# Cross-attention pair on eight cores: score products of 50 rows in pairs, inverse sums through VectorE's 32x32 turns, biases added on GpSimd

## The diff under test

Layer 0: the bias no longer enters by a product; `tva` is two tiles of two chunks, and GpSimd adds both bias rows. The low part of `ctx` goes from VectorE to GpSimd, the high parts of `x` and `y` from GpSimd to ScalarE. Layer 1: each score product has 50 rows (three parts of 16 and two rows of the maxima), and the even and odd heads of a pair stand on rows 0 to 49 and 64 to 113; the stacks are filled by DMA alone. The maxima products have 64 rows and 512 columns. The values are turned, weighed and turned back on VectorE. The output bias is added to the residual on GpSimd. The calls of all engines and the use of the banks have a new order, and each bank has its own list of uses.

```diff
-            mm(o, mean_64[:], cb_hl[:], start=True, stop=False)
...
+            def add_bias(b, h):
+                part = ta[:, b % 2, 2 * h:2 * h + 2].rearrange("p k (w c) -> p k w c", w=2)[:, :, :, 0:P]
+                tt(part, part, bias_row[:].rearrange("p (w c) -> p w c", w=2).unsqueeze(1).broadcast_to([P, 2, 2, P]), ALU.add
+                   ).then_inc(sem["ta_biased"], 1)
...
-                last = mm(tile(name), kstack[:, b % 2, 2 * p + odd], qstack[:, b % 2, p], start=True, stop=not masked)
+                names = [f"st{b}{2 * p + odd}" for odd in range(2)]
+                for name in names:
+                    wait_bank(pe, name)
+                for odd, name in enumerate(names):
+                    r = slice(64 * odd, 64 * odd + ROWS)
+                    last = mm(tile(name), ks[r, p, b % 2], qs[r, b % 2, p], start=True, stop=not masked)
...
-                    for i, name in enumerate(names):
-                        p = c % 2 * 2 + i
-                        r = slice(32 * p, 32 * p + 32)
-                        last = mm(tile(name)[:, 2 * P * half:2 * P * (half + 1)], qh[r, b % 2, c // 2 * 2 + half],
-                                  kph[r, b % 2], start=half == 0, stop=half == 1 and not masked)
+                for odd, name in enumerate(names):
+                    r = slice(64 * odd, 64 * odd + 64)
+                    last = mm(tile(name), qh[r, b % 2, g], kph[r, b % 2], start=True, stop=not masked)
...
-            def turn_sums(b, odd):
-                for g in range(G):
-                    last = nc.tensor.transpose(tile(f"dn{b}{odd}")[:, bass.ts(g, P)], sides[:, odd, bass.ts(g, P)], ident)
-            def spread_inverse(b):
-                for g in range(G):
-                    last = nc.tensor.transpose(tile(f"rep{b}")[:, bass.ts(g, P)], at[:, bass.ts(g, P)], ident)
-            def weigh_out(b, piece):
-                tt(at[:, c], sides[:, 0, c], tile(f"rep{b}")[:, c], ALU.mult).then_inc(at_done, 1)
+            def turn_values(b, h):
+                nc.vector.transpose(turned[:].rearrange("x i c -> x (i c)"), tile(f"o{b}{h}")).then_inc(sem["turned_done"], 1)
+                nc.vector.reciprocal(sum_inv[:], turned[:, :, HD]).then_inc(sem["inv_done"], 1)
+                tt(weighed[:], turned[:, :, 0:HD], sum_inv[:].unsqueeze(2).broadcast_to([P, 4 * G, HD]), ALU.mult
+                   ).then_inc(sem["weighed_done"], 1)
+                nc.vector.transpose(at[:, 2 * h:2 * h + 2].rearrange("x g (i l) -> x i g l", i=4),
+                                    weighed[:].rearrange("x (i g) d -> x i (g d)", i=4)).then_inc(sem["at_done"], 1)
...
-                    mm(tile(f"wo{b}"), mean_64[:], bo_hl, start=False, stop=False)
+            def residual(b):
+                tt(x2[:, :, b], x2[:, :, b], bo_cols.unsqueeze(2).broadcast_to([P, KC, P]), ALU.add
+                   ).then_inc(sem["residual_done"], 1)
...
-            def place_k(b):
-                for p, src in enumerate((kph, kph, kpl)):
-                    cp(kstack[r, j, 2 * p:2 * p + 2], src[r, j].bitcast(F32)).then_inc(k_placed, 1)
-            def place_q(b):
-                for p, src in ((0, qh), (2, qh), (1, ql)):
-                    cp(qstack[r, j, p], src[r, j].bitcast(F32)).then_inc(q_placed, 1)
```

More of the change, by code:

```diff
@@ L43, with bank_plan, build_xattn @@
 ONE = P
[L44 to L50, removed]
-C_ID = 0
[L54 to L74, removed]
[4 rows of a table removed]
-)
-ATTEND_USES = (
[7 rows of a table removed]
-)
[L91 to L98, removed]
-    return plan
-def build_xattn(nc, x, ctx, xT, ctxT, mask, w0, b_t, Wq, Wkv, Wo, end_rows, consts, out):
+A0 = P + 1
+TW = 2 * A0
+BW = P + 1
+W0_V = P
+W0_ALL = 3 * P
+C_ID = 0
+C_HEADS = C_ID + P
+C_BQ = C_HEADS + HP
+C_BO = C_BQ + G
+C_BK = C_BO + KC
+C_BV = C_BK + 1
+C_B0 = C_BV + 1
+C_BT = C_B0 + 1
+C_ALL = C_BT + 1
+ROWS = 3 * HD + 2
+SLOTS = (
[14 rows of a table added]
+)
+def bank_plan(slots):
+    plan = {}
+    for at, uses in enumerate(slots):
+        former = None
+        for name in uses:
+            plan[name] = (at, former)
+            former = name
+    return plan
+PLAN = bank_plan(SLOTS)
+def build_xattn(nc, x, ctx, xT, ctxT, mask, w0, Wq, Wkv, Wo, end_rows, consts, out):
     es = ExitStack()
@@ new lines, in stack_q @@
+            def stack_q(b, part):
+                if part == 0:
+                    wait(sp, "st_ps", b - 2, 2 * HP - 1)
+                wait(sp, "ql_done" if part == 1 else "qh_done", b // 2, G - 1)
+                src = ql if part == 1 else qh
+                for odd in range(2):
+                    r = 64 * odd + HD * part
+                    sp.dma_start(qs[r:r + HD, b % 2].rearrange("d p g l -> d p (g l)").bitcast(F32),
+                                 src[64 * odd:64 * odd + 64, b % 2].rearrange("r g l -> r (g l)").bitcast(F32)
+                                 ).then_inc(qstack_in[b], 16)
@@ L436, in _ @@
         def _(pool):
-            one_col = one.broadcast_to([P, N])
-            multiply = nc.gpsimd.tensor_tensor
+            tt = nc.gpsimd.tensor_tensor
             def ones():
@@ L481, in spread_k, with ctx_low @@
+            def ctx_low(u):
+                wait(pool, "eth_done", u)
+                tt(etl[:], et[:], eth[:].bitcast(F32), ALU.subtract).then_inc(sem["etl_done"], 1)
             def spread_k(u):
@@ L610, in energy @@
                 mm(o, high, zh[:, b % 2], start=True, stop=False)
[L611 to L624 removed]
+                if n == 0:
+                    wait(pe, "y_split", b)
@@ new lines, in energy, with attend @@
+                mm(o, low, zh[:, b % 2], start=False, stop=False)
+                if n == 0:
+                    wait(pe, "zl_done", b)
+                mm(o, high, zl[:, b % 2], start=False, stop=True).then_inc(sem["en_ps"], 1)
+            def attend(b):
+                wait(pe, "rowinv_done", b)
+                wait(pe, "tv_done", b)
+                for h in range(2):
+                    name = f"b{b}{h}"
+                    wait_bank(pe, name)
+                    for half in range(2):
+                        o = tile(name)[:, half * 256:half * 256 + BW]
+                        for n in range(KC):
+                            last = mm(o, att[:, b % 2, n, bass.ts(2 * h + half, P)], ta[:, b % 2, n, 0:BW],
+                                      start=n == 0, stop=n == KC - 1)
@@ L625, in attend, with context_project @@
                 last.then_inc(sem["b_ps"], 1)
-            def context_project(name, w, done):
-                wait_bank(pe, name)
-                o = tile(name)[:, 0:2 * P]
+            def context_project(o, w, u, done):
                 for k in range(KC):
                     mm(o, wkv_h[:, w, k], eth[:, k], start=k == 0, stop=False)
-                    mm(o, wkv_h[:, w, k], etl[:, k], start=False, stop=False)
-                    last = mm(o, wkv_l[:, w, k], eth[:, k], start=False, stop=k == KC - 1)
+                if w == 0:
+                    wait(pe, "etl_done", u)
+                    if u == 0:
+                        pe.wait_ge(wkv_ready, 1)
+                for k in range(KC):
+                    mm(o, wkv_l[:, w, k], eth[:, k], start=False, stop=False)
+                for k in range(KC):
+                    last = mm(o, wkv_h[:, w, k], etl[:, k], start=False, stop=k == KC - 1)
@@ L654, in q_project @@
                 if g == 0:
-                    wait(pe, "x2l_done", 2 * u + 1)
+                    wait(pe, "x2h_done", 2 * u + 1)
                     if u == 0:
@@ L661, in q_project @@
                     mm(o, wq_h[:, k, g], x2h[:, k], start=k == 0, stop=False)
-                    mm(o, wq_h[:, k, g], x2l[:, k], start=False, stop=False)
-                    last = mm(o, wq_l[:, k, g], x2h[:, k], start=False, stop=k == KC - 1)
-                last.then_inc(sem["q_ps"], 1)
-            def max_scores(b, c, masked):
-                wait(pe, "qh_done", b // 2, c // 2 * 2 + 1)
-                if c == 0:
-                    wait(pe, "kb_done", b // 2)
-                names = [f"mx{b}{2 * c + i}" for i in range(2)]
+                    mm(o, wq_l[:, k, g], x2h[:, k], start=False, stop=False)
@@ L673, in max_scores @@
+                if g == 0:
+                    wait(pe, "x2l_done", 2 * u + 1)
+                for k in range(KC):
+                    last = mm(o, wq_h[:, k, g], x2l[:, k], start=False, stop=k == KC - 1)
+                last.then_inc(sem["q_ps"], 1)
+            def max_scores(b, g, masked):
+                wait(pe, "qh_done", b // 2, g)
+                if g == 0:
+                    wait(pe, "kp_done", b // 2)
+                names = [f"mx{b}{2 * g + odd}" for odd in range(2)]
                 for name in names:
@@ L712, in values @@
-            def values(b, odd):
-                name = f"o{b}{odd}"
-                wait(pe, "v2_done", b, 1)
-                wait(pe, "prob_done", b, HP * odd + HP - 1)
-                wait_bank(pe, name)
-                for p in range(HP):
```

(175 more changed lines are left out.)

1024 lines of the change are left out of this document (402 added, 622 removed), and 25 rows, old and new, of tables (ATTEND_USES, PROJECT_USES, SLOTS).

## The computation

```python
# layer 0, for each batch element: x, y (ctx) are 128 x 512
x_q = einsum('oc,bcn->bno', w_qk, y); x_k = einsum('oc,bcn->bon', w_qk, x)
x_v = einsum('oc,bcn->bon', w_v, x) + b_v
attention = softmax(einsum('bnc,bcm->bnm', x_q, x_k))          # 512 x 512
attention = attention / (1e-07 + attention.sum(axis=1, keepdims=True))
x_r = einsum('bcn,bnm->bcm', x_v, attention)
x = x + relu(einsum('oc,bcn->bon', w_t, x - x_r) + b_t)
# layer 1: 32 query heads of 16, 8 key-value heads, 128 x 128 scores
q = x @ Wq + bq; k = ctx @ Wk + bk; v = ctx @ Wv + bv
scores = q k^T / 4 + mask; out = softmax(scores) @ v
x = out @ Wo + bo + x
return (x - mean) * rsqrt(var + 1e-06) * gamma + beta
```

## Baseline

| | before |
|---|---|
| time, median of 3 (lowest to highest) | 135.17 us (134.54 to 135.29) |
| span of the profiled execution, slowest core | 133.3 us |
| TensorE busy | 109.9 us (82%), 699 products |
| VectorE busy | 89.9 us (67%), 187 |
| ScalarE busy | 65.5 us (49%), 141 |
| GpSimd busy | 50.9 us (38%), 46 |
| chain that ended last | TensorE 54%, VectorE 24%, issue 8%, DMA 5%, ScalarE 5% |
| granted TensorE clock, mean of the slowest core | 0.963 |

### One profiled run, no edit

One profiled execution on the slowest core, in us unless ns is written; L12 is line 12 of the kernel. 1 busy time (PEld: TensorE's weight loads), 2 busy tenths in 40 slices (PEclk: granted clock), 3 DMA queues, 4 the chain that ended last, 5 costly groups with the idle time before them and its releaser, 6 DMA issues.

```text
span 133.3 us, 2100 instructions; the slowest of 8 cores (129.8 to 133.3 us)
## 1 busy us (share of the span) xinstructions
PE 109.9 (82%) x699; PEld 83.9 (63%) x699; DVE 89.9 (67%) x187; ACT 65.5 (49%) x141; POOL 50.9 (38%) x46
## 2 busy tenths in 40 slices
PE   0229994999979988899999999999789898999900
PEld 0127964899957877799884977764656424357800
DVE  0216973799999999999795195698995751212580
ACT  4107863960589725540576629423111965962300
POOL 8920029999959920060009132200030400030910
PEclk9999999999999999999999999999959959999995
DMA  4689999997000331950000100042691023000013
GB/s 110 145 230 298 294 290 267 291 283 273 4 2 2 79 86 38 207 127 15 0 0 10 39 0 5 22 99 59 170 208 30 2 73 135 1 33 9 10 37 125
DMA packets 8382, 13.69 MB, mean 103 GB/s; under 512 B 1200, under 2 KB 4656, under 8 KB 8112
## 3 DMA queue, kind: packets, MB, share of 16 engines
q1 hardware_dynamic: 8368, 13.51, 36.9%
HBM read 8.26 MB, written 1.05 MB: 70 GB/s over the span
## 4 chain that ended last, share of the span: by engine, by line
PE 54%; DVE 24%; issue 8%; DMA 5%; ACT 5%; SPq 1%; DVEq 0%
PE banks L719 7%; PE banks L623 6%; DVE maxima L1345 5%; DMA cst<-in_constants 5%; PE banks L707 5%; DVE kstack L1327 3%; PE banks L679 3%; PE banks L610 3%; PE banks L612 2%; PE banks L611 2%; DVE ta L1294 2%; PE banks L764 2%; PE banks L661 2%; PE banks L728 2%; PE banks L765 2%
## 5 line engine op out<-in xcount | busy, mean ns | idle before, releaser
L1038 ACT ACTIVATE prob<-banks 128x512 f32<-128x512 f32 x32 | 17.2, 604 | 9.1 <-PE banks L707 9.1
L1345 DVE TENSOR_REDUCE maxima<-banks 128x4 f32<-128x512 f32 x32 | 20.2, 682 | 2.1 <-PE banks L679 1.9
L512 POOL TENSOR_TENSOR atl<-at,ath 128x128 fp32r<-128x128 f32 (+1 forms) x7 | 5.6, 812 | 34.7 <-ACT ath L1061 34.7
L623 PE MATMUL banks<-ta,att 128*128 128x130 f32 x128 | 15.3, 276 | 0.0
L623 PEld LDWEIGHTS banks<-ta,att 128*128 128x128 f32 x128 | 14.8, 190 | 0.5 <-POOL ta L478 0.2
L1275 DVE TENSOR_REDUCE negmax<-banks 128x1 f32<-128x512 f32 x16 | 10.8, 689 | 3.4 <-PE banks L612 3.2
L973 ACT ACTIVATE att<-banks,negmax 128x512 f32<-128x512 f32 x16 | 10.9, 690 | 3.8 <-DVE negmax L1275 3.8
L707 PE MATMUL banks<-qstack,kstack 128*128 128x512 f32 x32 | 12.1, 449 | 0.7 <-ACT rows L1065 0.5
L661 PE MATMUL banks<-x2h,wq_h 128*128 128x256 f32 x32 | 9.5, 298 | 0.2 <-DVE x2l L1303 0.2
L719 PE MATMUL banks<-prob,v 128*32 128x512 f32 x64 | 9.3, 684 | 0.3 <-issue 0.3
L679 PE MATMUL banks<-kph,qh 32*128 32x256 f32 x64 | 7.8, 325 | 1.8 <-ACT qh L1028 0.9
(11 more groups left out here) (151 smaller groups left out, 292.1 us busy)
## 6 DMA issues: line engine op xcount, KB each, us to landing
qstack<-qh SPq DMA_DIRECT2D x12, 128.0 KB, 2.4
xs<-in_x SPq DMA_DIRECT2D x4, 256.0 KB, 6.8
ys<-in_ctx SPq DMA_DIRECT2D x4, 256.0 KB, 9.3
et<-in_ctx_turned SPq DMA_DIRECT2D x2, 512.0 KB, 8.9
x<-in_x_turned SPq DMA_DIRECT2D x2, 512.0 KB, 11.5
rows<-in_Wq SPq DMA_DIRECT2D x1, 1024.0 KB, 14.9
prob<-in_Wo SPq DMA_DIRECT2D x1, 1024.0 KB, 8.9
end_b<-in_end_rows SPq DMA_DIRECT2D x1, 768.0 KB, 7.5
```

Source lines behind the costliest of these rows:

```text
L623: last = mm(o, att[:, b % 2, n, bass.ts(2 * h + half, P)], ta[:, b % 2, n, 0:BW], start=n == 0, stop=n == KC - 1)
L1038: activation(prob[:, 2 * p + odd], tile(f"st{b}{kv}"), exp_f).then_inc(sem["prob_done"], 1)
L1345: red(maxima[:, b % 2, 0, :, p, g:g + 2].rearrange("x o g -> x g o"), tile(f"mx{b}{t}").rearrange("x (g o s) -> x g o s", g=2, o=2), AX.X, ...
```

## Timing with the edit

Run time went down by 15.0%.

The changed kernel takes 115.03 us (median of 4 runs, 114.57 to 115.70) against 134.91 us for the kernel before (median of 4 runs, one more than above, 134.54 to 135.29): ratio 0.850, 95% interval 0.847 to 0.854. The experiments ran on other chips: the kernel before takes 134.3 us on that of the first four, 135.6 us on that of the next four and 136.1 us on that of the last, so differences between times of different chips are uncertain by about 1 us, and the ratios are the safer numbers.

What follows compares the result with a forecast made beforehand. TensorE was taken to bound the middle, with VectorE as full from 50 to 60 us. 9 us from TensorE, 2 from VectorE's casts and 1 in the last batch made 12 us less: 123 us, range 116 to 134.

Steps and rivals of the forecast that it cites:

- the sum's account of waits: Gains outside TensorE's work: 2 us from earlier first scores of a pair, 1 us in the last batch.
- What goes from TensorE, 11.4 us: TensorE products removed by the change, at the prices in the chain of waits: 11.4 us in all.
- bias products 3.4: Ahead of the value projection: 16 bias products of 258 columns go, 0.21 us each, 3.4 us.
- turns of the sums and inverses 7.1: On TensorE: 48 turns of the sums and their inverses go, four in 0.59 us, 7.1 us.
- output bias 0.9: Output bias products on TensorE go: about four times the 0.23 us of a 512-column product, 0.9 us.
- The price of the score products: The 32 score products priced as before, 0.23 us each, as no row showed two 50-row products side by side.
- The merged row of four in 0.43 us: Four 32-row products of 256 columns, in pairs on different rows, take 0.43 us, read as one column after another.
- 80% of it comes off the end: Some 80% of the 11.4 us lies where TensorE sets the pace, so 9 us comes off.
- 2 us from VectorE's casts: VectorE loses 4.7 us of casts into the stacks, so a pair's first scores start sooner; counted as 2 us.
- The order of calls, priced at nothing: The new order had no gain in the sum; it appeared only as a risk of products waiting.
- 1 us for the shorter chain of the values: The last batch loses a copy, two turns and a spread for one VectorE sequence: 1 us.
- The strongest way to the other side: Products wait for GpSimd and VectorE, gaps spread the 0.83 clock: 138 us; slower by over 0.5% given 0.16.

Runs made afterwards that it cites:

- the first four: Changed kernel with score products over 128 rows, 114.70 us; 48 idle turns, 117.75; maxima products halved, 116.65; all removed products put back, 119.35.
- the next four: Kernel before with stacks by DMA alone, ratio 1.014; new load order, 137.07 us; both, 1.013. Changed kernel with late value projections moved back, 122.57 us.
- the last: Changed kernel with 48 idle turns placed in the chain of each value block, VectorE waiting for them twice: 132.09 us.

## Afterwards

### Why the prediction was right in direction and short by 8 us

It forecast 123 us, 12 less than before, as 9 us of TensorE work, 2 us at VectorE and 1 us at the end; the time was 115.03, 19.9 less. The main cause of the measured outcome is when TensorE's products can run, not how many there are: with every removed product put back as idle work the changed kernel took 119.35 us, 15.6 us less than the kernel before, although it had 701 products to 699. That it is not their number is shown by this run; that it is their timing follows by exclusion and from single steps, the largest of which cost 7.5 us when taken back. The step that failed is the sum's account of waits: it gave all that is not TensorE work 3 us, and the new order of calls nothing.

- **What goes from TensorE, 11.4 us** (bias products 3.4, turns of the sums and inverses 7.1, output bias 0.9). The total was close and the parts were not: the starts of the products give 3.0 for the value projection without its bias, 5.9 for the turns and 1.8 for the output bias, 10.7 in all. The 0.21 us for a bias product was read at 14 us, just behind the core's first products of 512 columns, which take 0.43 us each (0.23 from 17 us on); at 55 us the same bias products and their neighbours start 0.12 us apart. The price of the score products was wrong: the forecast kept 0.23 us each and took 32-row products as evidence that nothing runs side by side. In the kernel before a score product took 0.34 us from start to start, and the two 32-row products of a pair started 3 ns apart already. The merged row of four in 0.43 us hid it, though their pairs also followed only every 0.22 us, so that row could not settle the matter. With the 50-row pairs score products fell from 11.0 to 6.5 us; run over 128 rows in the changed kernel they took 9.0, so 2.5 us of this are the pairing. The Trainium skill, in "TensorEngine Tiling (Array Packing)", Key Properties, has tiles on different rows work independently; the starts 3 ns apart agree.
- **80% of it comes off the end.** At the end this was too high: put back in the changed kernel, 9.1 us of TensorE's time cost 4.3 us, 47%, and the score products run over 128 rows, 2.5 us longer on TensorE, left the time at 114.70 us. But it was not far off where the clock was kept: the median span of such cores rose by 6.6 us (110.4 to 117.0) with all products back and by 1.4 us with the score products alone. The difference is the clock: the changed kernel's slowest core had 6.8 us of it at half, after gaps that the products put back filled. The forecast saw a fall of the clock only in a slower kernel.
- **2 us from VectorE's casts.** Wrong in the kernel before: with the casts alone taken from it and done by DMA, its ratio was 1.014 (1.005 to 1.023). VectorE had 98% between 30 and 60 us and was still not the limit. The row that seemed to say so, 4.7 us for four casts, holds one that was held up to 3.4 us while GpSimd worked, behind which TensorE had query products to make.
- **The order of calls, priced at nothing.** This was the large omission. With all products put back 15.6 us of the gain remained (13.0 us on the cores that kept their clock), and the forecast had 3 us for all of it. How large a step of the order can be shows in one: value projections of the last two elements moved back behind the first maxima made the changed kernel 7.5 us slower (122.57 us), because `attend` of the third element then waits for ScalarE and GpSimd and starts 5 us later than at 48.9 us, and the clock falls after the gap.
- **1 us for the shorter chain of the values.** Too small a price by the sign of the last run: with two stops at TensorE put between the turned and the weighed values the kernel took 132.09 us, against 117.75 us with the same idle turns outside the chain. The two are from different chips, which makes it some 13 us. On cores that kept their clock it is some 8 us (122.3 to 124.0 against 114.0 to 116.0). The stops stand at places chosen for that run and not where the kernel before had its turns, so this is no measure of what the old chain cost. Between 84 and 119 us the kernel before falls some 8 us further behind the changed one with all products put back, 6 us on a core that kept its clock; the chain lies there, with much else.
- **The strongest way to the other side** (GpSimd's biases and VectorE's sequences open gaps, and the clock falls, 138 us) did not happen, but its mechanism exists: it appears as soon as the value projections come later, and in the run with the stops in the chain. In the changed kernel the early place of the projections keeps GpSimd's eight biases (1.20 us each, as estimated) off the path. VectorE's new steps take 1.9 us a block, where 1.6 was estimated.

What remains open: how the gain outside TensorE's products divides. The first energies start 4 us sooner (13.2 against 17.1 us), and no run shows what that is worth: the load order alone, put into the kernel before, made them start later (19.3 us), as GpSimd's two steps for x then held the second projection for 1.88 us, and its time was no better (137.07 us against 135.6). Load order and ScalarE's high parts together were not tried. Nor are the 7.5 us of the order and those of the chain additive by any run: together with 4.3 us for TensorE's products they exceed the gain. The prices are of single steps taken back from the changed kernel, and no order of before was rebuilt as a whole.

### What to carry to other kernels

Put removed work back as idle instructions before crediting its time: here a TensorE that was 85% busy took 9.1 us for 4.3, and most of the gain lay elsewhere. Compare cores with the same granted clock as well as the slowest ones, as work that fills a gap can keep the clock up and hide its own price (6.6 us here). Then ask of each block of calls what chain on other engines begins behind it, and place it where that chain ends before its reader is due; a block of 3 us of work, moved, changed the end by 7. And count the stops at the busiest engine inside a chain, not only the work done there: a stop makes both sides wait, and in some cores a slower clock follows.

### What the runs showed of the hardware

- A VectorE cast of 32x512 between SBUF tensors takes 0.42 us, but 3.4 us where GpSimd's large subtraction runs; it ends 0.3 us after that. In the kernel before, slowest core (two casts in the first row, then GpSimd's):

```profile
44.41 3.86 DVE L1327 CAST kstack<-kph 32x512 fp32r<-32x512 f32 x2
```

```profile
42.96 4.58 POOL L499 TENSOR_TENSOR wo_l<-prob,wo_h 128x2048 fp32r<-128x2048 f32 x1
```

 All eight cores show it. The Trainium skill, "GPSIMD Engine Reference", Specifications, has the two engines share their SBUF interfaces, with contention for some VectorE instructions; the trace agrees, and shows a wait of 3.0 us.
- Score products of 512 columns in pairs on rows 0 to 49 and 64 to 113 start 3 ns apart and take 0.33 us a pair; over 128 rows the same two take 0.23 to 0.34 us each.
- Before the last 8 us the granted clock fell to half for 3.4, 6.8 or 10.2 us at a time, shortly after gaps in TensorE's work of 0.4 to 2.7 us, though other cores with the same gaps kept it. In the run with the stops in the chain it did so on five of eight cores, whose spans were 125.0 to 129.7 us for four of them and 124.3 for the fifth, against 122.3 to 124.0 for those that kept it. In the kernel before, the five cores with such spells took 132.2 to 133.3 us, the three without 129.8 to 130.6.
